# A ranked node table without holes, sets of four tiles in the weighted scatter, and scaled sums in PSUM, in a two-layer graph network

**Trace summary.** The page is one execution under the profiler, slowest core; times in us unless marked ns, Lnnn a source line. Parts: engine busy times, 40 slices in busy tenths (PEclk is TensorE's granted clock), DMA queues, the critical chain, the costliest instruction groups (busy, mean ns, idle before and its releaser), DMA issues. The chain is left out here.

```text
span 6990.1 us, 125627 instructions
## 1 busy us (share of the span) xinstructions
PE 4706.7 (67%) x25196; PEld 3804.7 (54%) x25196; DVE 5234.4 (75%) x21641; ACT 3909.2 (56%) x10518; POOL 3925.4 (56%) x3950
## 2 busy tenths in 40 slices
PE   1244444444699999996888877999999977774000
PEld 0133333333599999993444437888888875442000
DVE  3255555555577777788999978999999988886666
ACT  0122222222477767776998987888888864443333
POOL 1366666666333333334444427777777767665776
PEclk8566566666799999998999998999999999997555
DMA  6766666666555444448999966544444439997998
GB/s 214 195 132 133 134 134 131 132 134 131 143 169 173 157 155 148 152 151 292 335 343 334 343 248 203 178 163 164 156 147 153 143 120 270 280 273 237 329 314 279
DMA packets 724985, 1402.23 MB, mean 201 GB/s; under 512 B 96134, under 2 KB 309108, under 8 KB 724568
## 3 DMA queue, kind: packets, MB, share of 16 engines
q1 hardware_dynamic: 483720, 903.12, 38.9%
q0 software_dynamic: 227168, 433.28, 24.2%
q10 hardware_dynamic: 13744, 62.56, 2.5%
HBM read 863.27 MB, written 727.67 MB: 228 GB/s over the span
## 5 line engine op out<-in xcount | busy, mean ns | idle before, releaser
L1349 POOL DMA_INDIRECT ed_gl<-xl,ed_idx x784 | 826.6, 1054 | 696.2 <-ACT ed_v L1376 447.4
L1956 PE MATMUL np_op<-np_w_part,np_hTa 128*128 128x258 f32 x6256 | 1042.4, 289 | 110.4 <-DVE np_lr L1860 106.9
L1526 PE MATMUL ed_spread<-ed_xe,ed_pick 128*128 128x258 f32 x2352 | 742.0, 426 | 347.9 <-DVE ed_pick L1405 306.2
L1956 PEld LDWEIGHTS np_op<-np_w_part,np_hTa 128*128 128x128 f32 x6256 | 859.3, 190 | 171.4 <-issue 164.6
L713 ACT ACTIVATE l_hd<-l_xd,l_nm,l_rs 128x256 f32<-128x256 f32 x392 | 213.7, 592 | 1315.5 <-DVE l_nm L858 1315.5
L920 POOL DMA_INDIRECT x<-l_sums,l_sidx x392 | 626.1, 1597 | 536.3 <-DMA x<-l_sums,l_sidx 324.2
L983 POOL DMA_INDIRECT xe<-np_lr,np_at x391 | 422.2, 1080 | 898.1 <-ACT np_lr L1172 868.1
L1211 PE MATMUL np_lp<-np_w_part,np_hTa 128*128 128x344 f32 x3128 | 800.1, 339 | 66.1 <-DVE np_g L1113 66.1
L1526 PEld LDWEIGHTS ed_spread<-ed_xe,ed_pick 128*128 128x128 f32 x2352 | 403.2, 197 | 759.4 <-DVE ed_pick L1405 572.9
L732 PE MATMUL l_row<-kept_ident,l_cols 128*128 128x128 f32 x392 | 127.7, 429 | 926.6 <-DVE l_met L814 911.0
L1841 DVE SCALAR_TENSOR_TENSOR np_mix<-np_l,np_fac,np_mix 128x128 f32<-128x128 f32 x1564 | 739.1, 531 | 1.4 <-ACT np_mix L1891 1.4
(11 more groups left out here) (275 smaller groups left out, 13939.5 us busy)
## 6 DMA issues: line engine op xcount, KB each, us to landing
oute<-ed_out SPq DMA_DIRECT2D x49, 2080.0 KB
xe<-l_zeros SPq DMA_DIRECT2D x196, 516.0 KB
ed_xe<-xe SPq DMA_DIRECT2D x98, 1032.0 KB
xl<-np_lr SPq DMA_DIRECT2D x65, 1548.0 KB
np_l<-xl SPq DMA_DIRECT2D x65, 1536.0 KB
ed_xe<-xe SPq DMA_DIRECT2D x98, 516.0 KB
oute<-ed_out SPq DMA_DIRECT2D x49, 1032.0 KB
xl<-np_lr SPq DMA_DIRECT2D x65, 774.0 KB
```

The lines of the kernel that those rows point to most:

```text
L1349: pool.indirect_dma_start(gl[t.slot % U][:].rearrange("p b w -> p (b w)"), None, xl, bass.IndirectOffsetOnAxis(idx[S.q][:, S.j:S.j + 1], 0 ...
L1526: ins = nc.tensor.matmul(spread[t.slot % 2][:, b, 0:WB], pick[t.slot % 3][:], xe_rows[c % 3][:, t.slot % 4, b, :], start=True, stop=True)
L1956: ins = nc.tensor.matmul(op[q][:, i, 0:G + 2], h[:, c * P:(c + 1) * P], w_parts[part][:, c, i, :], start=(n == 0), stop=(n == 3 * KC - 1))
```

**Starting point.**

- time, median of 3: 6966.31 us
- the profiled execution: time, span: 6991.81 us, 6990.1 us
- busy share of the span: TensorE, VectorE, ScalarE, GpSimd: 67%, 75%, 56%, 56%
- granted TensorE clock, 1000 to 1700 us (weighted scatter): 0.63
- granted TensorE clock, 4300 to 5000 us (second node phase): 1.00
- VectorE busy in 1000 to 1700 us, in 4300 to 5000 us: 369.63 us, 687.47 us
- GpSimd busy in 1000 to 1700 us, in 4300 to 5000 us: 468.76 us, 540.88 us
- DMA share in 1000 to 1700 us, in 3200 to 4000 us (first edge phase): 0.63, 0.94

**Task.**

```python
edge_index = stack([src, dst])
h = maximum(layernorm(x), 0)
x = x + segment_sum(edge_weight[:, None] * h[src], dst, N)        # weighted scatter
h = maximum(layernorm(x), 0)
x = x + gnn(h, edge_index)                                        # two GATv2 layers

def gatv2_conv(x, src, dst, Wl, Wr, att, bias, heads, ch, concat):    # src, dst with self loops
    xl, xr = (x @ Wl).reshape(n, heads, ch), (x @ Wr).reshape(n, heads, ch)
    g = xl[src] + xr[dst]
    e = einsum('ehc,hc->eh', leaky_relu(g, 0.2), att)
    p = exp(e - segment_max(e, dst, n)[dst])
    alpha = p / segment_sum(p, dst, n)[dst]
    return segment_sum(alpha[:, :, None] * xl[src], dst, n) + bias
# layer 1: 256 -> 4 heads x 128, concatenated, relu; layer 2: 512 -> 1 head x 256
```

**Modification.**

- The table of destination rows (`xr1`, `xr2`) holds all nodes, ranked: nodes with edges first, in order, then those without. The weighted scatter works out the place of every node (`rowidx`) and, for each tile, the rank of its first destination (`begin`). An edge tile reads 128 rows from that rank on. Zeros are written to 128 rows only, and the spreading passes are gone.
- The weighted scatter takes sets of M = 4 tiles in place of pairs, with 4 buffers in place of 6. The 0/1 matrices of a set are the triangle of its tile pairs: ten products in place of three for a pair.
- np2: ScalarE writes the scaled sums to one PSUM bank, and VectorE reads them there as it mixes; the attention vector, which had that bank, is read from SBUF. In ScalarE's beat the scaling comes behind the turn and the copy.
- np1: in VectorE's beat the sum of the two projections comes ahead of the rest of the split.

```diff
 def weighted_scatter(...):
-    T, U = k["t"], 6
+    T, U = k["t"], 4
...
-            for n in range(PAIRS):
-                sp.wait_ge(s["sums_ready"], n + 1)
-                sp.dma_start(xe[n * 2 * P:(n + 1) * 2 * P, :].rearrange("(p j) w -> p j w", j=2),
-                             zeros[:].unsqueeze(1).to_broadcast([P, 2, xe.shape[1]])).then_inc(cleared, 16)
+            for table in pads:
+                sp.dma_start(table, zeros[:, 0:table.shape[1]]).then_inc(cleared, 16)
...
-            pipeline(act, PAIRS, U, [(8, drain), (6, normalise), (5, deviation)])
+            pipeline(act, SETS, U, [(5, drain), (4, normalise), (3, deviation)])
...
-                nc.tensor.matmul(a[:, 0:D], one[c][:], h[:, 0, :], start=True, stop=False)
-                nc.tensor.matmul(a[:, 0:D], two[c][:, 0:P], h[:, 1, :], start=False, stop=True)
-                nc.tensor.matmul(a[:, D:2 * D], two[c][:, P:2 * P], h[:, 1, :], start=True,
-                                 stop=True).then_inc(s["acc_ready"], 1)
+                for j in range(M):
+                    for i in range(j, M):
+                        ins = nc.tensor.matmul(a[:, j * D:(j + 1) * D],
+                                               same[c][:, at_block[i] + j * P:at_block[i] + (j + 1) * P],
+                                               h[:, i, :], start=(i == j), stop=(i == M - 1))
+                ins.then_inc(s["acc_ready"], 1)
...
-            pipeline(pe, PAIRS, U, [(1, row_of), (7, total), (3, histogram)])
+            pipeline(pe, SETS, U, [(1, row_of), (5, total), (3, histogram)])
...
-            pipeline(dve, PAIRS, U, [(4, moments), (0, stage), (3, offset), (2, match), (2, hot), (4, index),
-                                     (5, inverse), (3, statistics), (5, shift)])
+            pipeline(dve, SETS, U, [(4, inverse), (0, stage), (3, offset), (4, shift), (2, match), (3, index), (2, hot),
+                                    (3, statistics), (3, moments)])
...
-                wait_count(pool, added, 32 * t.n)
+                wait_count(pool, added, 16 * M * t.n)
                 settle(pool, k["passed"]["pool"])
-                for i in range(2):
+                for i in range(M):
                     pool.indirect_dma_start(x1, bass.IndirectOffsetOnAxis(sidx[t.slot][:, i:i + 1], 0),
...
-            pipeline(pool, PAIRS, U, [(9, scatter), (1, gather)])
+            pipeline(pool, SETS, U, [(6, scatter), (1, gather)])
...
 def row_scatters(...):
-        nc.gpsimd.tensor_copy(at[S.q][:, 0:w], k["lastidx"][:, bass.ds(S.start, w)]).then_inc(s[at_ready], 1)
+        nc.gpsimd.tensor_copy(at[S.q][:, 0:w], k["rowidx"][:, bass.ds(S.start, w)]).then_inc(s[at_ready], 1)
...
-                                None, bounds_check=k["t"] * P - 1, oob_is_err=False).then_inc(scattered[S.q], 16)
+                                None, bounds_check=k["n"] + P - 1, oob_is_err=False).then_inc(scattered[S.q], 16)
...
 def node_projections(...):
-                     [(16, rest), (19, add), (21, own_score), (6, statistics), (6, R.final(moments)),
+                     [(19, add), (16, rest), (21, own_score), (6, statistics), (6, R.final(moments)),
...
-def spread_last(nc, k, name, xe):
...
 def edge_softmax(...):
-                sp.dma_start(xe_rows[c % 3][:].rearrange("p j b w -> p j (b w)"),
-                             xe[bass.ds(t.n * P, 4 * P), :].rearrange("(j p) w -> p j w", p=P)
-                             ).then_inc(xe_in[c % 3], 16)
+                for j in range(4):
+                    first = sp.value_load(k["begin"][0:1, bass.ds(t.n + j, 1)], min_val=0, max_val=k["n"])
+                    sp.dma_start(xe_rows[c % 3][:, j].rearrange("p b w -> p (b w)"),
+                                 xe[bass.ds(first, P), :]).then_inc(xe_in[c % 3], 16)
...
-                                        rk[r][:, S.j, 1:2], None, ALU.is_equal).then_inc(s["pick_ready"], 1)
+                                        k["place"][:, 0:1], None, ALU.is_equal).then_inc(s["pick_ready"], 1)
...
 def node_hidden(...):
-        hT, a2 = ph.ps("hT", [P, F]), ph.ps("a2", [P, 512])
+        hT, scaled = ph.ps("hT", [P, F]), ph.ps("scaled", [P, F])
...
                 dve.wait_ge(s["scaled"], t.n + 1)
+                wait_count(dve, s["turned"], t.n - 2)
...
-                                                         in1=m[:, h * C:(h + 1) * C], op0=ALU.mult, op1=ALU.add)
+                                                         in1=scaled[:, h * C:(h + 1) * C], op0=ALU.mult, op1=ALU.add)
...
-                wait_count(act, s["turned"], t.n - 2)
+                wait_count(act, s["mixed"], t.n)
                 for h in range(H):
-                    ins = nc.scalar.activation(m[:, h * C:(h + 1) * C], b["agg"][S.q][:, j, h * C:(h + 1) * C],
+                    ins = nc.scalar.activation(scaled[:, h * C:(h + 1) * C], b["agg"][S.q][:, j, h * C:(h + 1) * C],
...
-                     [(10, scale), (13, turn), (13, high), (18, magnitude), (7, R.first(exponents))], R.tiles - 1)
+                     [(13, turn), (13, high), (10, scale), (18, magnitude), (7, R.first(exponents))], R.tiles - 1)
```

More of the change, by code:

```diff
@@ L619, in _, with weighted_scatter @@
                     at_n += 1
-def weighted_scatter(nc, k, x, x1, firsts_d, lasts_d, lastv, xe):
-    T, U = k["t"], 6
-    assert T % 2 == 0
-    PAIRS = T // 2
+def weighted_scatter(nc, k, x, x1, firsts_d, lasts_d, lastv, rowv, pads):
+    T, U = k["t"], 4
+    assert T % M == 0
+    SETS = T // M
+    at_block = [P * i * (i + 1) // 2 for i in range(M + 1)]
     D = x.shape[1]
@@ L638, in weighted_scatter @@
         ph = Phase(nc, ctx, "l0")
[L639 to L655, removed]
@@ L656, in weighted_scatter @@
-        row = [ph.ps(f"row{q}", [P, 512]) for q in range(2)]
[L657 to L662, removed]
+        cols = [ph.sb(f"cols{q}", [P, M, 4]) for q in range(U)]
@@ new lines, in weighted_scatter @@
+        gidx = [ph.sb(f"gidx{q}", [P, M], I32) for q in range(U)]
+        xd = [ph.sb(f"xd{q}", [P, M, D]) for q in range(U)]
+        hd = [ph.sb(f"hd{q}", [P, M, D]) for q in range(2)]
+        st = [ph.sb(f"st{q}", [P, M, 6]) for q in range(U)]
+        mv = [ph.sb(f"mv{q}", [P, M, 2]) for q in range(U)]
+        sd = [ph.sb(f"sd{q}", [P, M]) for q in range(U)]
+        rs = [ph.sb(f"rs{q}", [P, M]) for q in range(U)]
+        nm = [ph.sb(f"nm{q}", [P, M]) for q in range(U)]
+        same = [ph.sb(f"same{q}", [P, at_block[M]]) for q in range(U)]
@@ new lines, in weighted_scatter @@
+        met = [ph.sb(f"met{q}", [P, at_block[M]]) for q in range(2)]
+        before = [ph.sb(f"before{q}", [P, M]) for q in range(U)]
+        way = [ph.sb(f"way{q}", [P, M]) for q in range(U)]
+        off = [ph.sb(f"off{q}", [P, M]) for q in range(U)]
+        sidx = [ph.sb(f"sidx{q}", [P, M], I32) for q in range(U)]
+        sums = [ph.sb(f"sums{q}", [P, M, D]) for q in range(U)]
+        row = [ph.ps(f"row{q}", [P, 512]) for q in range(2)]
+        acc = [ph.ps(f"acc{q}", [P, M * D]) for q in range(2)]
@@ new lines, in weighted_scatter @@
+        at_lo = [ph.sb(f"at_lo{q}", [P, M, P], BF16) for q in range(2)]
+        at_hi = [ph.sb(f"at_hi{q}", [P, M, NH], BF16) for q in range(2)]
+        counts, some, ones = ph.sb("counts", [P, NH]), ph.sb("some", [P, NH]), ph.sb("ones", [P, P])
+        totals = [ph.sb(f"totals{q}", [P, NC, P]) for q in range(2)]
+        last, empty, gap = ph.sb("last", [P, NH]), ph.sb("empty", [P, NH]), ph.sb("gap", [P, NH])
+        placed = [ph.sb(f"placed{q}", [P, NH]) for q in range(2)]
+        place_t = [ph.sb(f"place_t{q}", [P, NC, P], I32) for q in range(2)]
@@ L668, in weighted_scatter @@
-        ends_in, lastv_out, lastv_in = ph.sem("ends_in"), ph.sem("lastv_out"), ph.sem("lastv_in")
+        count_ps, chain_ps = ph.ps("count", [P, 512]), ph.ps("chain", [P, 512])
+        bank = [chain_ps, count_ps]
+        zeros, cleared, at_first_in = ph.sb("zeros", [P, pads[0].shape[1]]), ph.sem("cleared"), ph.sem("at_first_in")
+        ends_in, values_out, values_in = ph.sem("ends_in"), ph.sems("values_out", 2), ph.sems("values_in", 2)
+        begin_in = ph.sem("begin_in")
         gathered, added = ph.sems("gathered", U), ph.sem("added")
@@ new lines, in _ @@
+            for q, (values, idx) in enumerate(((lastv, k["lastidx"]), (rowv, k["rowidx"]))):
+                sp.wait_ge(s["place_t_ready"], q + 1)
+                for c, (first, width) in enumerate(CH):
+                    sp.dma_start(values[first * P:(first + width) * P].rearrange("(h l) -> h l", l=P),
+                                 place_t[q][0:width, c, :]).then_inc(values_out[q], 16)
+                sp.wait_ge(values_out[q], 16 * NC)
+                sp.dma_start(idx[:, 0:whole].rearrange("p (s j) -> p s j", j=J),
+                             values[0:whole * P].rearrange("(s p j) -> p s j", p=P, j=J)).then_inc(values_in[q], 16)
+                sp.dma_start(idx[0:R.rest, whole:whole + 1],
```

(85 more changed lines are left out.)

168 lines of the change are left out of this document (67 added, 101 removed).

**Effect.** The kernel now needs 6.5% less time.

The changed kernel takes 6518.88 us (median of 4 runs, 6513.1 to 6523.79) where the kernel before took 6968.02 us beside it: a ratio of 0.9355, 95% interval 0.9339 to 0.9371. That is 449 us less; 400 were forecast.

What follows compares the result with a forecast made beforehand. GpSimd was taken to pace the weighted scatter, and TensorE's waits, chiefly for VectorE, to cost time in the node phases. Savings of 264 + 80 + 30 + 40 - 15, about 400 us, gave 6,565 us, range 6,400 to 6,720.

Steps and rivals of the forecast that it cites:

- the weighted scatter: Weighted scatter, GpSimd: four tiles between waits let gather issues (5.5 us) cover the last scatter's landing; 264 us less.
- The first node phase: First node phase: TensorE waits 66 us for np_g; putting the sum first wins perhaps 30 us.
- The second node phase: Second node phase: an operand in PSUM cuts VectorE's mixing step from 531 ns to about 0.35 us; 80 us less.
- The edge phases: Both edge phases: they move the same bytes in smaller transfers and were left as they are, no change.
- the way to lose: Set gains nothing and SyncE's address reads hold each of 784 edge tiles 0.8 us: about 7,440 us; slower 0.05.
- The spreading passes: Two spreading passes: their gathers, stores and barriers go; 40 us less together, by estimate.
- The tail of the scatter phase: End of the weighted scatter: its longer tail was to cost 15 us.

**Why the prediction came out right, and where a step of it missed.**

The total held: 6,565 us was forecast, 6518.88 measured, 400 us less against 449. The weighted scatter gave 293 us, VectorE's loop in the first node phase coming to lie elsewhere 115, the scaled sums in PSUM 101; the second edge phase took 40 back. The terms did not all hold. The first node phase gave 85 us more than forecast for a reason that the forecast did not have, and the second edge phase lost 40 that were put at nothing: that the total came out this near is in part luck.

**Main cause, the weighted scatter: the set's effect right, with a second cause beside it.** The forecast was that four tiles between two waits let the gather issues (5.5 us) cover the landing of the last scatter (4.45 us), 264 us less. Of these 4.45 us the landing itself was 3.5; the other 0.9 lie between it and the next issue, in every run with pairs. The scatters' span fell by 293 us, 1547.6 to 1254.4, and a set takes 12.97 us where 13.2 were forecast. With sets of four and the zero writes put back beside them the span was 1257.7 us, so the set alone accounts for 290 us. What the forecast did not see: the landing was slow because of the zero writes. With pairs kept and the zeros gone it took 2.2 us, the next scatter came 3.16 us after the issue, 0.1 us of the wait was left, and the span was 1303.2 us, 244 us less. The two parts of the change remove the same wait, and their gains do not add.

**The first node phase: right in sign, wrong in cause and size.** Forecast: putting the sum of the projections first saves TensorE half of a 66 us wait, 30 us. Measured: 115 us, and none of it from that order; with the order undone the phase took 1194.6 us, against 1195.5. VectorE's loop of 18 tiles fetched its instructions anew on every round, and stood about 4.7 us (85.4 us over 18 times) at the loop's start. TensorE waited for it, and with each wait its granted clock fell to 0.5 for 3.4 to 6.8 us; by an estimate from the matmuls' starts the standstills cost 73 of the 115 us and the lower clock 43. The change made VectorE's program ahead of this loop 37 instructions shorter, and so moved the loop to where it stays loaded. The old kernel with 91 idle instructions ahead of that loop took 6867.71 us against 6973.61, and the phase 1197.3 us, the granted clock at 1.00; with 130 of them the phase stayed at 1311.5. The forecast's step that failed was to take the 66 us of TensorE's wait for np_g as a matter of order: all of it came in 18 pieces of up to 4.0 us, once a round, which the number of waits would have shown.

The Trainium skill ("Runtime: NRT & Kernel Launch", Instruction fetch mechanics) says that a taken branch to a target outside the instructions held forces a fetch ahead of going on. The trace agrees: pauses of 4.7 us on the mean with instruction packets beside them. The same section has blocks of 16 KiB, 256 instructions. Here the packets of this queue are 8.2 KB. Counted in blocks of 256, both the 130 and the 91 added instructions should have ended the pauses; counted in 128, only the 91, and that is what happened. The measurement decides for this loop. As a general rule the count of blocks is not settled: the second node phase's loop after the change reaches five instructions into a fourth block of 128, and shows no pauses.

**The second node phase: right, on an incomplete reading.** Forecast: an operand in PSUM takes the mixing step from 531 to about 350 ns and saves 80 us. Measured: 341 ns and 101 us; with that buffer back in SBUF the step took 536 ns and the phase 129 us more. TensorE's named wait for the copies fell by only 57 us (107 to 50); its weight loads stood idle 171 us before and 76 after, which is most of the 101. The reading behind the 531 was incomplete. The step of the output phase that it was held against has only one of its two operands in PSUM. And the mixing step was never slower by itself: its median was 343 ns before. Groups of four were held up to twice their time when GpSimd added the two projections at the same moment. By the Trainium skill ("SBUF — State Buffer", Who interferes with whom) a VectorE instruction with two SBUF inputs contends with a GpSimd instruction that reads SBUF; the trace agrees, with 1.12 against 2.20 us. Part was given back: the own score, now with two SBUF inputs, went from 466 to 653 ns on the mean, its shortest staying at 467.

**The edge phases: a step that failed.** Forecast: they stay as they are, the same bytes in smaller transfers. The second took 665.4 us, 40 more. It was named as the way to lose, at 0.8 us a tile; it cost about 0.1 (40 us over 392 tiles). With fixed addresses in place of the register reads, and the same small transfers, it took 616.4 us: the reads, not the transfers, made SyncE the limit, at 13.4 us a group of eight tiles. Up to 21 of the 49 us between the two are five stops at the start of SyncE's loop, which the reads made longer by 192 instructions. The first edge phase, with about 20 us a group (999 us over 49), hides most of this. It was 9 us longer than before; but the old kernel with 91 idle instructions, which has no such reads, was 8 longer too (998.5), so that these 9 us are due to the reads is not shown.

**The spreading passes: mis-sized.** 40 us were forecast for both, the two gaps shrank by 17, from 62 to 45: most of such a gap is not the pass but the way from one phase to the next, which stays. The tail of the scatter phase grew by 1 us, not 15.

**To carry to other kernels.**

An idle time that the profile puts down to "issue", of several us and once a round of a loop, was here a matter of where the loop's instructions lie, or of how many they are, and not of their order: a few idle instructions ahead of the loop test it, and a gain in a stage that a change hardly touched should be tested that way before the change is thanked. Two edits that remove the same wait are priced by one of them, with the other in place. Where a step's mean lies far above its median, look for the engine beside it before looking at the step.

**What was not expected of the hardware.**

- Plain zero writes beside them, 67 GB/s (93.1 MB on their queue from 300 to 1700 us), made indirect scatter-adds issued in pairs land 3.5 us after the end of their issue in place of 2.2. In sets of four, beside 82 GB/s of zeros, the last one landed after 2.7 us in place of 2.2; why less is not shown.
- A loop of 349 instructions on VectorE stood still about 4.7 us a round at one place of the instruction stream and not at all at another. With the lower TensorE clock at each stop, 113 us of the phase's 1310 hung on the place. VectorE's longer loops of the edge phases, 808 and 517 instructions, stood still in five rounds each before the change as well, 19.7 and 22.1 us in all; SyncE's there did so only with the reads.
- Four table fetches with addresses read from SBUF took SyncE 3.65 to 5.38 us in the second edge phase (median 4.19), without the read 1.77 to 4.11 (median 2.91).
